# One layer of a token tower: merges in halves, other groups on ScalarE, GpSimd's work reordered

**Profiler page.** The page is one execution under the profiler, slowest core; times in us unless marked ns, Lnnn a source line. Parts: engine busy times, 40 slices in busy tenths (PEclk is TensorE's granted clock), DMA queues, the critical chain, the costliest instruction groups (busy, mean ns, idle before and its releaser), DMA issues.

```text
span 193.7 us, 2917 instructions; the slowest of 8 cores (188.6 to 193.7 us)
## 1 busy us (share of the span) xinstructions
PE 153.0 (79%) x1021; PEld 124.3 (64%) x1021; DVE 146.3 (76%) x329; ACT 107.7 (56%) x218; POOL 105.3 (54%) x92
## 2 busy tenths in 40 slices
PE   7299099898999577899829579587995978299992
PEld 5288076556479476789729568475784878286472
DVE  6424177898989999999942399995993983988494
ACT  2010103546999799989363033199699593015860
POOL 4880023311009999399999980699939319113000
PEclk9859759999999999999985978999997899879758
DMA  4677700000000000000000000000000000100102
GB/s 36 106 166 133 130 14 0 0 0 0 3 0 2 0 3 3 0 0 3 0 0 0 0 0 3 0 0 0 5 2 0 0 3 0 41 0 3 41 0 81
DMA packets 5538, 3.78 MB, mean 19 GB/s; under 512 B 2402, under 2 KB 4948, under 8 KB 5524
## 3 DMA queue, kind: packets, MB, share of 16 engines
q1 hardware_dynamic: 4980, 3.56, 9.3%
q0 software_dynamic: 256, 0.03, 0.5%
q10 hardware_dynamic: 288, 0.01, 0.1%
HBM read 2.81 MB, written 0.79 MB: 19 GB/s over the span
## 4 chain that ended last, share of the span: by engine, by line
PE 32%; ACT 20%; POOL 20%; DVE 13%; issue 7%; DMA 7%; DVEq 0%; POOLq 0%
POOL skip L532 7%; PE banks L1196 7%; DVE e L1081 6%; DMA feat<-in_tok_table,tok_sb 6%; ACT abar L726 5%; ACT prod L736 5%; PE banks L1353 4%; PE banks L1330 3%; POOL w L350 3%; POOL feat L452 3%; DVE acc L1100 3%; PE banks L1375 2%; PE banks L1374 2%; POOL w L354 2%; PE banks L1214 2%
## 5 line engine op out<-in xcount | busy, mean ns | idle before, releaser
L1330 PE MATMUL banks<-bidiag,w 128*128 128x129 f32 (+1 forms) x384 | 51.5, 288 | 12.3 <-DVE e L1081 8.4
L1081 DVE TENSOR_TENSOR_SCAN e<-banks,abar 128x512 f32<-128x512 f32 x48 | 56.0, 1205 | 4.5 <-PE banks L1330 4.5
L1330 PEld LDWEIGHTS banks<-bidiag,w 128*128 128x128 f32 x384 | 47.9, 201 | 14.5 <-DVE e L1081 8.5
L350 POOL TENSOR_TENSOR w<-s,bc 128x1024 f32<-128x1024 f32 x15 | 29.6, 1972 | 13.5 <-DVE s L1005 13.5
L1353 PE MATMUL banks<-ident,e 128*128 128x128 f32 x192 | 29.9, 310 | 5.9 <-DVE e L1081 3.8
L726 ACT ACTIVATE abar<-xT_lo,abias_lo 128x512 f32<-128x512 f32 x32 | 22.6, 734 | 21.3 <-DVE e L1081 21.2
L1353 PEld LDWEIGHTS banks<-ident,e 128*128 128x128 f32 x192 | 24.9, 160 | 9.4 <-issue 5.4
L1100 DVE SCALAR_TENSOR_TENSOR acc<-banks,bc,acc 128x192 f32<-128x192 f32 x72 | 24.9, 406 | 6.2 <-PE banks L1353 6.1
L532 POOL TENSOR_TENSOR skip<-skip,prod 128x768 f32<-128x768 f32 x12 | 21.8, 1818 | 13.7 <-ACT prod L736 13.2
L1196 PE MATMUL banks<-up 128*128 128x256 bf16 x120 | 18.0, 298 | 1.4 <-DVE wx_hi L835 1.4
L476 POOL TENSOR_SCALAR rstd<-mv 128x4 f32<-128x4 f32 x5 | 2.0, 401 | 29.7 <-DVE mv L870 29.7
(11 more groups left out here) (217 smaller groups left out, 251.3 us busy)
## 6 DMA issues: line engine op xcount, KB each, us to landing
out_h<-xn SPq DMA_DIRECT2D x4, 192.0 KB, 2.0
w2raw<-in_ffn_w2T SPq DMA_DIRECT2D x1, 576.0 KB
vid_b<-in_var_ids SPq DMA_DIRECT2D x2, 256.0 KB, 5.6
wraw_lo<-in_ffn_w1T SPq DMA_DIRECT2D x1, 384.0 KB, 6.5
aa_row<-in_alpha_a SPq DMA_DIRECT2D x1, 384.0 KB, 8.1
wraw_hi<-in_ffn_w1T SPq DMA_DIRECT2D x1, 192.0 KB, 10.2
feat<-in_tok_table,tok_sb POOLq DMA_INDIRECT x8, 3.9
aw_row<-in_alpha_w SPq DMA_DIRECT2D x1, 96.0 KB
```

What stands on the lines that cost most here:

```text
L350: first = eng.tensor_tensor(w[:, slot, :, 0:2, :], s[b][:, :, 0:P].unsqueeze(2).broadcast_to([P, JB, 2, P]), of_states.broadcast_to([P, JB ...
L1081: nc.vector.tensor_tensor_scan(e[:, tile % ER, :], v_ps[:, tile % VR, :], abar[:, tile % AR, :], 0.0, ALU.add, ALU.mult).then_inc(scan_don ...
L1330: last = nc.tensor.matmul(v_ps[:, tile % VR, j * P:j * P + cols], w[:, group % WR, j, r, :], bidiag[:, 0:cols], start=(j == 0), stop=(j == ...
```

**Timings so far.**

| what | before |
|---|---|
| median of 3 runs | 195.16 us (192.98 to 197.05) |
| profiled execution | 195.47 us |
| its span, slowest core | 193.7 us (others from 188.6 us) |
| TensorE matmul busy | 153.0 us (79%) |
| VectorE busy | 146.3 us (76%) |
| ScalarE busy | 107.7 us (56%) |
| GpSimd busy | 105.3 us (54%) |
| chain that ended last | PE 32%, ACT 20%, POOL 20%, DVE 13%, issue 7%, DMA 7% |

**Computes.**

```python
def attn(x, A_log, D_param, W_bc, W_dt, W_dtp, b_dt, rms_scale):    # x = layernorm(h)
    A = -jnp.exp(A_log)                                             # 192 x 16
    B_sel, C_sel = split(x @ W_bc)
    delta = softplus(x @ W_dt @ W_dtp + b_dt)
    delta = soft_clamp(delta * rsqrt(mean(delta**2) + 1e-6) * rms_scale)
    half = 0.5 * delta[..., None] * A
    A_bar = (1 + half) / (1 - half)
    Bx = sqrt(delta)[..., None] * B_sel / (1 - half) * 0.5 * (x + x_prev)
    all_h = associative_scan(h[t] = A_bar[t] * h[t-1] + Bx[t])
    y = sum(C_sel * all_h, axis=-1)                                 # over the 16 states
    return y + D_param * x
def ffn(x0, ...):                                                   # x0 = layernorm(h)
    x1 = quant_act(x0) @ quant_w(w1).T                              # 192 -> 768
    x1 = gelu(x1 * alpha_w1 * mean(alpha_a1) + b1)
    return quant_act(x1) @ quant_w(w2).T * alpha_w2 * mean(alpha_a2) + b2
h = h + attn(layernorm(h)); h = h + ffn(layernorm(h))
```

**Change tried.** Merges are done in two halves of two token blocks each, in both batches, and each waits only for the accumulations of its half. In batch 1 ScalarE takes groups 8, 10 and 12 in place of 9, 11 and 13. GpSimd's product of 1,024 elements per partition becomes two of 512 (in the helper that VectorE also uses for group 0). Batch 1's skip term is queued after the merge of batch 0 instead of before the additions of group 3, and the addition of the down bias one group later. The steps for the quantisation, the rounding and the down projection of batch 0's feed-forward move by one tile (the first rounding from step 14 to 15, the second from 18 to 19).

```diff
--- before.py
+++ after.py
@@ -75,8 +75,8 @@
     TILES = GROUPS * TG
     VR, WR, AR, ER = 3, 4, 6, 6
 
-    BY_ACT = (1, 3, 5, 9, 11, 13)
-    PRODUCTS_AT = (6, 12, 18, 30, 36, 42)
+    BY_ACT = (1, 3, 5, 8, 10, 12)
+    PRODUCTS_AT = (6, 12, 18, 27, 33, 39)
     JOIN = 6
     LO, HI = 0.0001, 10.0
     MID, HALF = (HI + LO) / 2.0, (HI - LO) / 2.0
@@ -347,8 +347,10 @@
 
             b, g = divmod(group, GROUPS)
             slot, of_states = group % WR, bc[b][:, :, 2 * g:2 * g + 2].unsqueeze(3)
-            first = eng.tensor_tensor(w[:, slot, :, 0:2, :], s[b][:, :, 0:P].unsqueeze(2).broadcast_to([P, JB, 2, P]),
-                                      of_states.broadcast_to([P, JB, 2, P]), ALU.mult)
+            for half in range(2):
+                js = slice(half * JB // 2, (half + 1) * JB // 2)
+                first = eng.tensor_tensor(w[:, slot, js, 0:2, :], s[b][:, js, 0:P].unsqueeze(2).broadcast_to([P, JB // 2, 2, P]),
+                                          of_states[:, js].broadcast_to([P, JB // 2, 2, P]), ALU.mult)
             if group == 0:
                 first.then_inc(first_w_ready, 1)
             return eng.tensor_tensor(w[:, slot, :, 2, :].rearrange("p j (a d) -> p j a d", a=2),
@@ -378,7 +380,7 @@
 
         STATISTICS_AT, SHIFT_H1_AT, QUANT_H1_AT, ROUND_H1_AT, XQ_AT = 2, 4, 5, 5, 6
         UP_AT, SCALE_AT = (9, 10, 11, 13, 14, 16), (11, 16)
-        QUANT_AT, ROUND_AT, DOWN_AT, SCALED_AT = (13, 18), (14, 18), (20, 22), 20
+        QUANT_AT, ROUND_AT, DOWN_AT, SCALED_AT = (14, 19), (15, 19), (21, 23), 21
 
 
         FRONT_AT = {("act", -4): (("sum_squares", 1),),
@@ -518,9 +520,12 @@
 
             def merge(b):
 
+                so_far = acc_before(b * GROUPS + JOIN)
                 pool.wait_ge(prod_added, products_before((b + 1) * GROUPS))
-                pool.wait_ge(acc_step, acc_before(b * GROUPS + JOIN))
-                pool.tensor_tensor(skip[b][:, :, :], skip[b][:, :, :], acc[b][:, :, :], ALU.add).then_inc(merged, 1)
+                for half in range(2):
+                    part = slice(half * JB // 2, (half + 1) * JB // 2)
+                    pool.wait_ge(acc_step, so_far - JB * (1 - half))
+                    pool.tensor_tensor(skip[b][:, part, :], skip[b][:, part, :], acc[b][:, part, :], ALU.add).then_inc(merged, 1)
 
             def add_products(group):
 
@@ -558,7 +563,6 @@
                     build_w(1)
                 if group == GROUPS + 1:
                     rstd_of_h1()
-                    add_down_bias(0)
                 if group + 2 < BATCH * GROUPS:
                     build_w(group + 2)
                 if group == 0:
@@ -566,12 +570,14 @@
                     skip_terms(0)
                 if group == 2:
                     scaled_input(1)
-                if group == 4:
+                if group == GROUPS - 1:
                     skip_terms(1)
                 if group - 1 in BY_ACT:
                     add_products(group - 1)
                 if group % GROUPS == JOIN:
                     merge(group // GROUPS)
+                if group == GROUPS + 2:
+                    add_down_bias(0)
                 if group == BATCH * GROUPS - 1:
                     first_result(0)
             pool.wait_ge(acc_step, acc_before(BATCH * GROUPS))
@@ -1089,14 +1095,15 @@
                 if acc_before(group) == acc_before(GROUPS * b):
                     dve.wait_ge(started, JB * (b + 1))
                 dve.wait_ge(eT_ready, 2 * group + half + 1)
-                if g == JOIN:
-                    dve.wait_ge(merged, b + 1)
+                joins = g == JOIN
+                if joins:
+                    dve.wait_ge(merged, 2 * b + half + 1)
                 for nn in range(2):
                     n = N + 2 * g + nn
                     for j in (2 * half, 2 * half + 1):
                         step = acc_before(group) + JB * half + 2 * nn + j % 2
                         after(dve, acc_step, step - 1 if nn else step - JB)
-                        so_far = skip[b] if g == JOIN and nn == 0 else acc[b]
+                        so_far = skip[b] if joins and nn == 0 else acc[b]
                         nc.vector.scalar_tensor_tensor(acc[b][:, j, :], e_ps[:, j, nn * D:(nn + 1) * D],
                                                        bc[b][:, j, n:n + 1], so_far[:, j, :], ALU.mult,
                                                        ALU.add).then_inc(acc_step, 1)
```

**Effect.** Run time went down by 5.4%.

The changed kernel takes 183.63 us (median of 4 runs, 182.83 to 185.88) against 194.39 us (192.98 to 197.05; four runs, among them the three of the first measurement) for the kernel before: a ratio of 0.9456, with a 95% interval from 0.9346 to 0.9565.

What follows compares the result with a forecast made beforehand. The prediction took the 48-tile loop as the bound, with VectorE busiest and its waits the gain. Batch 0's 3.7 us plus batch 1's 4.3 us made 8.0 us: 195.2 - 8.0 = 187.2 us, range 184.0 to 191.6.

Steps and rivals of the forecast that it cites:

- 3.7 us of skip term: Batch 0, GpSimd's queue: taking out the two skip-term operations of about 1.86 us starts the first merged accumulation 3.7 us earlier.
- 0.9 us of half a merge: Batch 0, first merge: its first half frees VectorE after about half of 1.81 us, 0.9 us earlier.
- 0.9 us of split products: Batch 0, GpSimd: two products of 512 cost 0.24 us more than one of 1,024, four times, 0.9 us lost.
- without a gap up to the first merge: Batch 0: GpSimd works without idle time until the first merge, for which VectorE waits 5.10 us.
- 7.1 us of waits: Batch 1, VectorE: waits of 1.45, 3.28 and 2.35 us have their cause moved; 4.3 us of the 7.1 kept.
- the term of 1 us for a late w: Batch 1: GpSimd's products arrive just in time, a new wait of about 1 us.
- that of 1.45 us for the merge: Batch 1: this wait goes, as product additions end before the merge and the last accumulation ahead is VectorE's own.
- that of 3.28 us: Batch 1: wait with TensorE held up by ScalarE's GELU behind group 11's products; its cause is moved.
- that of 2.35 us: Batch 1: wait with the down projection behind a rounding queued after group 13's products; its cause is moved.
- the down projection behind the transposes: Batch 1: a likely new wait, the down projection sitting behind the transposes, about 0.7 us.
- A wait for the shift of h1: Batch 1, ScalarE: a likely new wait, group 8's products meeting the shift of h1, about 1 us.
- The fear of the other side: Batch 1: GpSimd, with 3.6 us more split products and the skip term, delivers w late; it ends at 194 us.

**Why the gain was larger than forecast, point by point.**

The main cause of the outcome: waits of VectorE that the queues of GpSimd and ScalarE caused were taken away, 4.0 us in batch 0 and 5.5 us in batch 1. VectorE's waits in batch 0's loop went from 9.63 to 5.64 us and the loop from 58.34 to 54.51 us; in batch 1's they went from 9.49 to 4.00 us and the loop from 53.48 to 47.87 us (medians of the eight cores). The work of VectorE stayed at 146 to 147 us. By parts: with the old groups and steps of batch 1 put back, the changed kernel took 189.1 us instead of 183.6, and batch 1's loop 3.7 us longer; with the steps alone put back that loop took 1.8 us longer, which leaves about 2.0 us for the groups, a difference and not a run. With the early skip term put back the kernel took 187.6 us (3.6 us in batch 0). Whole merges cost 0.9 and 0.5 us in the two loops. Of batch 1's 5.6 us these runs place 4.3; some 0.3 go with the split product, and about 1 us is left open: the move of the down bias was not run alone.

**Batch 0 (forecast 3.7 us, measured 3.8): right in the sum, with two readings that were not.** The prediction said that GpSimd's queue sets the first merge, so that 3.7 us of skip term and 0.9 us of half a merge come off and 0.9 us of split products is added. The runs gave 3.60, 0.86 and 0.54 us: 3.60 + 0.86 - 0.54 = 3.9 us. The split was priced too high, because the page's means (1,972 and 1,104 ns) hold operations from all parts of the kernel; in the timeline, a product of 1,024 took 1.91 us and two of 512 together 2.05 us, so 0.14 us each, not 0.24. Rows of GpSimd and VectorE of the kernel before, slowest core:

```profile
81.55 3.74 POOL L532 TENSOR_TENSOR skip<-skip,prod 128x768 f32<-128x768 f32 x2 [3.11 <-ACT prod L736]
103.44 1.22 DVE L1081 TENSOR_TENSOR_SCAN e<-banks,abar 128x512 f32<-128x512 f32 x1 [4.22 <-PE banks L1330]
109.77 0.74 DVE L1100 SCALAR_TENSOR_TENSOR acc<-banks,bc,skip 128x192 f32<-128x192 f32 x2 [5.10 <-POOL skip L523]
```

GpSimd was said to work without a gap up to the first merge; it waits 3.11 us for ScalarE's products, and is without a gap only from 81.55 us on. The skip term and the four split products that count stand behind that point, so the sum is not touched. And VectorE had two waits here, 4.22 us for w through TensorE and 5.10 us for the merge. After, only one of 5.31 us is left: the prediction named the merge's wait, and it was the other one that vanished. Both hang on the same GpSimd queue, so the sum was right all the same.

**Batch 1 (forecast 4.3 us, measured 5.6): the old waits went as said; the price of the new ones was the step that failed.** The prediction counted 7.1 us of waits that go and took off 2.8 us for new ones (its three terms add up to 2.7). What failed is the term of 1 us for a late w: products of GpSimd that come late, arriving just in time, cost nothing. No wait of VectorE in batch 1 ends at w, and TensorE waits for none either. The prediction counted arriving just in time as a wait, and here it was none. Its terms leave 5.5 us of waits (9.88 - 7.08 + 2.7), and 4.00 us were left: of the 1.5 us between them this term has 1.0 and the two short waits named next 0.7, and the others nearly cancel.

Of the old waits (9.88 us on the slowest core) that of 1.45 us for the merge is gone, that of 3.28 us became 0.25 us, that of 2.35 us became 0.44 us, and two of 0.29 and 0.41 us, which the prediction left out, went too; one of 2.10 us, for ScalarE's copy behind group 9's products, became one of 1.88 us behind group 10's. The merge's wait went by two causes where the prediction had one, the new groups: with the merges whole again 0.94 us of it was left, with the old groups and steps 0.63 us.

Of the new ones, the down projection behind the transposes cost 0.44 instead of 0.7 us. A wait for the shift of h1 came, with 1.43 us where 1 us was forecast, but not by the cause that the prediction gave, group 8's products ahead of it on ScalarE; that the term came near was luck. ScalarE's rows of the changed kernel, slowest core:

```profile
114.03 2.60 ACT L742 ACTIVATE prod<-banks,bc 128x192 f32<-128x192 f32 x8 [0.52 <-PE banks L1360]
...
117.87 0.72 ACT L732 ACTIVATE abar<-xT_lo,abias_lo 128x512 f32<-128x512 f32 x1 [0.39 <-DVE e L1087]
118.50 1.85 ACT L759 ACTIVATE xq_raw<-acc,shift,rstd 128x192 f32<-128x192 f32 x4
```

The products had ended at 116.6 us, and ScalarE stood idle for 0.39 us before the decay ahead of the shift. The shift even began sooner than before, 4.4 us after the statistics instead of 5.7. What is new is on VectorE's side: group 8's accumulations, 2.7 us, no longer stand between its scans and the quantisation that needs the shift, so it gets there early and waits.

**A part that the sum did not have: TensorE's clock (0.9 us in the tail, cause open).** Before, TensorE stood idle for 1.99 us in batch 1, waiting for ScalarE's GELU, and then ran at half clock. TensorE's timeline on core 0 of the kernel before:

```profile
142.42 0.39 PE L1374 MATMUL banks<-xqT,wq_lo 128*128 128x512 bf16 x1 [1.99 <-ACT up L746]
142.74 0.39 PE L1375 MATMUL banks<-xqT,wq_hi 64*128 64x512 bf16 x1
143.06 2.68 PE L1353 MATMUL banks<-ident,e 128*128 128x128 f32 x12
```

The same core, busy us and count of each engine in windows of 2 us, granted clock after them:

```profile
140.00:142.00 2.00, 0.43 (x4) 0.24 (x3) 1.36 (x2) 2.00 (x5) 1.45 (x1) 1.00 0.00 0
142.00:144.00 2.00, 1.58 (x7) 1.13 (x8) 0.00 (x0) 1.81 (x4) 1.92 (x2) 0.81 0.00 0
144.00:146.00 2.00, 2.00 (x12) 2.00 (x11) 1.51 (x5) 1.93 (x2) 2.00 (x2) 0.50 0.00 0
```

At 0.50 TensorE is at the lower of its two levels (1.2 instead of 2.4 GHz), and twelve transposes took 2.68 us there, against 1.53 us for the same twelve behind the same GELU in the changed kernel on that core. What this cost in batch 1 is no term of its own: it is part of the wait for these transposes, 3.13 us on this core and 3.28 us on the slowest, that the sum had. The same windows over the whole of batch 1 and the 14.5 us behind it, on the slowest core, before and then after:

```profile
120.67:174.48 53.81, 42.35 (x315) 36.50 (x315) 43.54 (x82) 32.82 (x60) 33.00 (x26) 0.94 0.02 5
174.48:188.90 14.42, 14.40 (x81) 8.68 (x79) 10.70 (x28) 10.19 (x22) 2.02 (x2) 0.76 0.05 15
```

```profile
114.07:161.93 47.86, 40.52 (x319) 34.13 (x320) 43.69 (x82) 33.39 (x60) 35.22 (x32) 1.00 0.02 5
161.93:176.40 14.47, 13.97 (x78) 8.08 (x76) 10.64 (x28) 10.19 (x22) 2.02 (x2) 0.76 0.05 15
```

In batch 1 the clock is full after the change on seven of the eight cores (0.96 on the eighth; 0.93 or 0.94 on all before). In the first 14.5 us of the tail it was 0.76 to 0.80 on all eight cores before; after, three cores have 0.76 to 0.78 and five 0.88 to 1.00, and these take 18.4 to 18.7 us where the others take 19.1 to 19.6. That gives the tail's 0.9 us in the median of the cores; the slowest core is not among the five, and its tail took 19.22 us before and 19.07 us after. Whether the change causes it is open: kernels with the same batch 1 had both kinds of cores in other numbers (medians of 18.5 to 19.1 us), and no run isolated it.

**The rest.** The first scan came 0.45 us earlier, which lies within the scatter between kernels (56.3 to 59.3 us). 3.83 + 5.61 + 0.92 + 0.45 = 10.8 us. These are medians over the cores of one execution each, so it is in part chance that they meet the 10.8 us between the timed runs: on the slowest cores of the same two executions the parts are 3.76, 5.95, 0.15 and 2.84 us, together 12.7 us. The two loops agree both ways, the tail and the start do not. The starting value counted too: 195.16 us was the median of three runs, with a fourth it was 194.39 us, and 13 runs beside the last experiments gave 193.85 us, so 187.2 us stood on a base that was about 1 us high. From 187.2 down to 183.6 us, batch 1 has 1.3 us, the tail 0.9, the base 0.8, the start 0.45 and batch 0 0.1; only the first is a step of the prediction's mechanism that the runs show to be wrong. A range of 3.2 us to the fast side was too narrow for them together.

**The fear of the other side (a late w in batch 1, 194 us)** did not come true: GpSimd had 35.2 us of work in the 47.9 us of that loop, and no scan there waited for w.

**What to carry to other kernels.**

Where the engine that sets the loop still waits for a sixth of it (19 of 112 us here), list its waits and ask for each in whose queue the released work stood and behind what. Moving a job that nobody waits for out of the stretch before a join gave back its full length here (a skip term of 3.7 us, 3.6 us of the loop), because its engine stood idle for longer than that behind the join. Moving work between groups of equal cost can gain without any work taken away, if it ends the queue's work ahead of the join instead of at it (about 2 us here). Do not price a wait for work that a count shows to arrive in time, and look at what an engine reaches sooner when something leaves its own queue: that made the one new wait of some size here (1.43 us). TensorE's granted clock in the loop rose from 0.94 to 1.00 as its idle gaps went; a wait that stood at half clock holds that loss already, so it is not to be added twice. And read the base from more than three runs if the forecast range is a few microseconds.

**What the runs showed of the hardware.**

VectorE's quantisation of h1, a tensor_scalar from SBUF to SBUF on 768 elements, took 0.56 us or up to 2.15 us in these kernels, and what decided it was the GpSimd operation under way when it began: on every core of all eight kernels it ended 0.41 to 0.48 us after that operation did. GpSimd's and VectorE's rows of the changed kernel:

```profile
118.43 2.05 POOL L352 TENSOR_TENSOR w<-s,bc 128x512 f32<-128x512 f32 x2
120.38 0.56 DVE L1114 TENSOR_SCALAR xq_raw<-xq_raw 128x768 f32<-128x768 f32 x1 [1.43 <-ACT xq_raw L759]
120.43 1.41 POOL L356 TENSOR_TENSOR w<-s,bc 128x512 f32<-128x512 f32 x1
```

The second half of the product had nearly ended, and the quantisation took 0.56 us. GpSimd's next product then took 1.41 us instead of the usual 1.05: it was held in its turn. In the kernel before the quantisation took 0.84 us, beginning 0.4 us ahead of the end of a product of 1.90 us. With the whole product in the changed kernel it took 1.38 us, beginning with a product of 1.05 us; with the kernel before and batch 1's new schedule, where it met a product of 1.90 us at its start, 2.15 us. The quantisation of 1,536 elements took 1.02 us with GpSimd idle and 1.73 us in the changed kernel, where it met a product. The scans, which read one operand from PSUM, took 1.19 to 1.21 us in the mean with GpSimd busy throughout and with GpSimd idle. The Trainium skill has a rule for the quantisation under "SBUF — State Buffer", section "Who interferes with whom": VectorE in its two-port modes, which a tensor_scalar can enter, and GpSimd share a pair of ports, and whoever comes first has it for the whole instruction. These traces agree, with the 0.41 to 0.48 us above and the 1.41 us of the product that came second.

The split of GpSimd's long product is no cure for this, though it looks like one: the quantisation falls from 1.38 to 0.56 us. By the two timelines it begins 6.3 us after the statistics of h1 in both kernels. The whole product ended just ahead of that, so that the next one was already under way; the split one ended 0.1 us later, just behind it. A difference of 0.13 us in the product's end decided it, not the length of a half. The split gains 0.3 us in the loop of batch 1 and costs 0.5 us in batch 0 by the second starts. It is about even: 183.1 us without it and 183.6 us with it, which these runs do not tell apart.
